# Setup of modulation and scan weights as a strand beside the first batches, one order per batch, and lighter GpSimd work

**Profiler page.** The page is one execution under the profiler, slowest core; times in us unless marked ns, Lnnn a source line. Parts: engine busy times, 40 slices in busy tenths (PEclk is TensorE's granted clock), DMA queues, the critical chain, the costliest instruction groups (busy, mean ns, idle before and its releaser), DMA issues.

```text
span 5014.9 us, 72865 instructions
## 1 busy us (share of the span) xinstructions
PE 3934.0 (78%) x25876; PEld 2538.3 (51%) x25876; DVE 4169.4 (83%) x5553; ACT 3671.2 (73%) x8614; POOL 4121.6 (82%) x1964
## 2 busy tenths in 40 slices
PE   5677778888878888888888888888888888888655
PEld 3544445555545555555555555555555555555333
DVE  5225788878888889888989999999999999999885
ACT  0235777667877778887778888888888888888754
POOL 0005888878989899988989999999999999999995
PEclk7777888878889899988989999999999999999866
DMA  4003443334433344444334444444444444444441
GB/s 111 9 6 75 99 110 86 77 86 92 105 94 79 93 104 102 95 103 101 89 85 103 101 110 104 98 111 104 109 96 90 99 105 102 101 106 102 104 99 39
DMA packets 321212, 462.24 MB, mean 92 GB/s; under 512 B 55457, under 2 KB 148777, under 8 KB 320845
## 3 DMA queue, kind: packets, MB, share of 16 engines
q1 hardware_dynamic: 320846, 457.58, 39.1%
HBM read 378.74 MB, written 78.20 MB: 91 GB/s over the span
## 4 chain that ended last, share of the span: by engine, by line
PE 25%; ACT 12%; DVE 12%; POOL 7%; issue 3%; DMA 1%; SPq 0%; POOLq 0%; DVEq 0%; ACTq 0%
PE ps L168 9%; POOL S_X L760 4%; ACT ps L701 4%; PE ps L371 3%; PE ps L390 3%; PE ps L795 3%; DVE ps L716 3%; DVE S_X L716 3%; POOL S_X L773 2%; DVE A_sm L428 2%; PE ps L158 2%; PE ps L399 1%; ACT A_ring L467 1%; DVE S_X L731 1%; PE ps L210 1%
## 5 line engine op out<-in xcount | busy, mean ns | idle before, releaser
L760 POOL TENSOR_TENSOR S_X<-S_slot,S_bc 128x1024 f32<-128x1024 f32 x1024 | 2395.9, 2360 | 108.9 <-PE ps L795 56.7
L701 ACT ACTIVATE ps<-S_slot,acol 128x256 f32<-128x256 f32 x4096 | 1731.3, 466 | 238.1 <-DVE S_X L731 186.2
L716 DVE TENSOR_TENSOR_SCAN ps<-ps,S_X 128x512 f32<-128x512 f32 x1024 | 1235.3, 1217 | 149.5 <-ACT ps L701 91.6
L773 POOL TENSOR_TENSOR S_X<-S_X,S_bc 128x1024 f32<-128x1024 f32 x512 | 1209.8, 2365 | 148.3 <-DVE S_X L716 145.7
L716 DVE TENSOR_TENSOR_SCAN S_X<-ps,S_X 128x512 f32<-128x512 f32 x1024 | 1221.6, 1207 | 64.8 <-ACT ps L701 61.0
L795 PE MATMUL ps<-S_X,sum 128*32 128x256 f32 x8192 | 659.5, 422 | 99.8 <-POOL S_X L773 92.3
L731 DVE TENSOR_TENSOR S_X<-ps,S_bc 128x512 f32<-128x512 f32 x1024 | 688.0, 681 | 23.0 <-DVE ps L716 1.4
L339 POOL TENSOR_TENSOR T_ke<-T_ke,T_xh 128x512 f32<-128x512 f32 x64 | 81.2, 1269 | 400.4 <-ACT T_xh L332 397.8
L795 PEld LDWEIGHTS ps<-S_X,sum 128*32 128x32 f32 x8192 | 203.1, 114 | 402.3 <-issue 184.6
L428 DVE TENSOR_REDUCE A_sm<-ps 128x4 f32<-128x1024 f32 x256 | 313.2, 1223 | 103.4 <-PE ps L371 95.6
L390 PE MATMUL ps<-A_qP,A_kP 32*128 32x256 f32 x2048 | 322.2, 436 | 83.1 <-ACT A_ring L467 44.6
(11 more groups left out here) (306 smaller groups left out, 7220.1 us busy)
## 6 DMA issues: line engine op xcount, KB each, us to landing
S_slot<-scr_dd SPq DMA_DIRECT2D x1024, 256.0 KB, 4.6
scr_dd<-C_dd SPq DMA_DIRECT2D x64, 1024.0 KB, 5.1
S_bc<-scr_bc SPq DMA_DIRECT2D x256, 256.0 KB, 5.5
C_mod<-scr_mod SPq DMA_DIRECT2D x32, 512.0 KB, 6.3
L_xin<-in_x SPq DMA_DIRECT2D x32, 256.0 KB
out_x<-xs SPq DMA_DIRECT2D x32, 256.0 KB, 5.4
T_gate<-scr_mod SPq DMA_DIRECT2D x32, 128.0 KB
set_wc<-in_L_cond_Wc SPq DMA_DIRECT2D x2, 1024.0 KB, 6.9
```

Source lines behind the costliest of these rows:

```text
L701: ins = a.activation(B["bank"][half_at(b, u, i)][:, n * T:(n + 1) * T], B["slot"][:, s, j, 0, :], ACT.Exp, scale=K.k["acol"][:, s, LINES * ...
L716: v.tensor_tensor_scan(line(x if u in ON_POOL else decay), line(decay), line(x), 0.0, ALU.mult, ALU.add).then_inc(S.scan.sem, 1)
L760: g.tensor_tensor(B["X"][:, u % RING], B["slot"][:, s, :, 1, :], rep(B["bc"][:, s, q, :], 1, LINES), ALU.mult).then_inc(S.b.sem, 1)
L773: g.tensor_tensor(B["X"][:, u % RING], B["X"][:, u % RING], rep(B["bc"][:, s, NQ + q, :], 1, LINES), ALU.mult).then_inc(S.cp.sem, 1)
```

**Timings so far.**

- median of 3 runs: 5025.66 us (5017.46 to 5047.12)
- the profiled execution: 5016.67 us, span 5014.9 us
- VectorE busy: 4169.4 us (83%)
- GpSimd busy: 4121.6 us (82%)
- TensorE busy, mean granted clock: 3934.0 us (78%), 0.881
- ScalarE busy: 3671.2 us (73%)

**Computes.**

```python
def L2(x, c, ...):                                   # x (32, 256, 256), c (32, 512)
    shift, scale, gate = split(silu(c) @ Wada.T + bada, 3)
    skip = ln(x, norm1_g, norm1_b) * (1 + scale[:, None, :]) + shift[:, None, :]
    h = ln(skip, norm2_g, norm2_b)
    mz, mx = h @ Wz.T + bz, h @ Wx.T + bx            # 512 channels
    z1 = ssm(mz @ Wc1.T + bc1, ...)                  # forward in time
    z2 = ssm(mz @ Wc2.T + bc2, ...)                  # backward in time
    out = ((z1 + z2) * silu(mx)) @ Wf.T + bf + skip
    return x + gate[:, None, :] * out

def ssm(u, Wdbc, Wdt, bdt, Alog, Dp):                # 16 states a channel
    dlt, Bm, Cm = split(u @ Wdbc.T, [64, 80])
    delta = softplus(dlt @ Wdt.T + bdt)
    h[t] = exp(-delta[t] * exp(Alog)) * h[t - 1] + delta[t] * u[t] * Bm[t]
    return sum_n(h[t] * Cm[t]) + u * Dp
```

**Modification.**

- The setup of the modulation (shift, scale, gate) and of all weights of the state-space layer leaves the setup block and becomes a strand W of TensorE, VectorE, ScalarE and the sync engine. It runs once, between the steps of the first layer of the first batches. It uses four PSUM banks in place of eight, and its tiles lie in the buffers of the scan, which nothing else uses yet. The state-space layer of batch 0 waits for its end.
- The setup block ends after the attention weights, the FiLM terms and the masks; its biases are stored ahead of the masks.
- The bias bf is added by TensorE as one more term of the product with Wf, ahead of the gate. GpSimd's addition of gate * bf and the fourth modulation row go.
- ON_POOL has 15 units of a batch where it had 16; the product with C of unit 31 moves to VectorE, in two halves.
- FIRST covers about the first two batches (265 letters for VectorE), and behind it one new TURN is repeated to the end.

The strand's steps are those of the old setup block with a yield between them. Shortened:

```diff
-ON_POOL = frozenset(range(1, UNITS, 2))
+ON_POOL = frozenset(range(1, UNITS - 1, 2))
...
+    sections["wf"] = slice(at, at + D)
+    return sections, at + D
...
 def c_pe(p, K, b):
     yield
+    if b == 0:
+        p.wait_ge(K.W.dve, K.W.done)
     p.wait_ge(S.act.sem, S.act.at(b, "xn1b"))
...
 def c_act(a, K, b):
...
     a.wait_ge(S.pe.sem, S.pe.at(b, "xT"))
+    if b == 0:
+        a.wait_ge(K.W.dve, K.W.done)
...
 def c_pool(g, K, b):
...
     g.wait_ge(S.pool.sem, S.pool.at(b, "r1"))
     g.tensor_tensor(xs, xs, x[:], ALU.add).then_inc(S.pool.sem, 1)
-    yield
-    g.wait_ge(S.pool.sem, S.pool.at(b, "r2"))
-    g.tensor_tensor(xs, xs, mo(3), ALU.add).then_inc(S.pool.sem, 1)
...
 def t_pe(p, K, b):
...
-        ins = matmuls(p, bk[:, t * D:(t + 1) * D], [(K.Sb["g"][:, b % 2, c, t * P:(t + 1) * P], k["wf"][:, c, :]) for c in range(KE)])
+        ins = matmuls(p, bk[:, t * D:(t + 1) * D], [(K.Sb["g"][:, b % 2, c, t * P:(t + 1) * P], k["wf"][:, c, :]) for c in range(KE)]
+                      + [(k["ones"][:, 0:P], k["bias"][:, K.at["wf"]])])
...
 def C_sp(q, K, b):
...
     if b:
-        q.wait_ge(S.pool.sem, S.pool.at(b - 1, "r3"))
+        q.wait_ge(S.pool.sem, S.pool.at(b - 1, "r1"))
+    else:
+        q.wait_ge(K.W.stored, 16)
     q.dma_start(B["mod"][:], K.scr["mod"][b].partition_broadcast(P)).then_inc(K.land["mod"].sem, 16)
...
-TURN = {
-    "PE": "STASATATSAASTATASATASCASCSTSSSSACSSCATSSLLCSLSALSLSLSSLSSLLSSCSLSTASAAAAASSCACCATASCACSACACATASSAS",
-    "Pool": "PSSSSSSSSCPSPSSPSSTPCCSPPCSCPSCSASSPSPSPSCPCPSSSSPSSLPSSSPS",
...
+FIRST = {
...
+    "SP": "LAWWALACCACCLsAsCCssSCSASCSCLStSsAsCCssSCSA",
+}
+TURN = {
+    "PE": "AAAAASCACSATACACACASTACSAASSTSASATASCTAATSATASTACASSCSASTSACTSASSSSCLSLLSCLSSASSLSLLSSLLSCSSLSTSAS",
+    "DVE": (
+        "PSPSSPPSSPPGLSACSSPSSPTTSTACSASPPASASASPASAPASSASPATTSPSGTSSTPSPCSSSSPPSSSPTSSTPTSSSPSPSSASPAGPSASSSPPSTLSSSPPSSLLSSPPSL"
+        "SSLSPPSGSSAPSSPLCLLSS"),
+    "ACT": (
+        "LLLSCSCCSCSSSASACSASSACASCTCSSSCSSCTSCSCCCASSCTSTASSASTASSATSATSSASSASCACSSASTSASSTTTSCTSSSCASSSSALSALSSCCASSCLASSLSSLSS"
+        "SLSLLCSCSSLSSL"),
+    "Pool": "SLSSCSPCCSSSSSCPSPSSCPSSSPCSPSPSSSPSSPTSSPSSSSPPSASPSPCSP",
+    "SP": "SCSCLStSsATsCCssSCSA",
+}
+ONCE = (w_pe, w_dve, w_act, w_sp)
...
+class ScanSetup:
+    def __init__(self, sem, Sb):
+        self.M = scan_setup_buffers(Sb)
+        self.pe, self.dve, self.act = sem("W_pe"), sem("W_dve"), sem("W_act")
+        self.got, self.stored, self.spread = {"scans": sem("W_ld")}, sem("W_stored"), sem("W_rows")
+        self.mark, self.names = {}, products_of_scans()
+        self.place = {n: i + 1 for i, n in enumerate(self.names)}
+    def bank(self, ps, name):
+        return ps[:, 4 + self.place[name] % 4, :]
+def w_dve(v, K, b):
+    Z, k = K.W, K.k
+    M, mark, t = Z.M, Z.mark, InTurn(v, Z.dve)
+    bank = lambda name: Z.bank(K.ps, name)
+
+    def evict(name, out, src, plus=None, scale=None):
+
+        t.ready().wait_ge(Z.pe, Z.place[name])
+        if plus is not None:
+            mark[name] = t.count(v.tensor_tensor(out, src, plus, ALU.add))
+        elif scale is not None:
+            mark[name] = t.count(v.tensor_scalar(out, src, scale, None, ALU.mult))
+        else:
+            mark[name] = t.count(v.tensor_copy(out, src))
+
+    for n in range(8):
+        yield
+        evict("wada%d" % n, M["wadaT"][:, n // 2, n % 2 * 384:(n % 2 + 1) * 384], bank("wada%d" % n)[:, 0:384])
...
+    for s in range(2):
+        q = str(s)
+        for i in range(KE):
+            yield
+            evict("wcT%d%s" % (i, q), M["wcT"][:, i, :], bank("wcT%d%s" % (i, q))[:, 0:E])
+        yield
+        evict("wdT" + q, M["wdT"][:], bank("wdT" + q)[:, 0:KE * (R + 2 * N)].rearrange("p (k r) -> p k r", k=KE))
+        yield
+        evict("wdt" + q, k["wdt"][0:R, s, :], bank("wdt" + q)[0:R, 0:E])
+        for i in range(KD):
+            yield
+            evict("wcz%d%s" % (i, q), k["wcz"][:, s, i, :], bank("wcz%d%s" % (i, q))[:, 0:E], scale=g2[:, i:i + 1])
+        for f in range(KE):
+            yield
+            evict("wczT%d%s" % (f, q), M["wczT"][:, f, :], bank("wczT%d%s" % (f, q))[:, 0:D])
...
+    Z.done = t.n
...
+def w_pe(p, K, b):
...
+    def free(name):
+        if Z.place[name] > 4:
+            p.wait_ge(Z.dve, mark[names[Z.place[name] - 5]])
...
+def w_sp(q, K, b):
...
+    q.wait_ge(Z.dve, Z.mark["mod"])
+    q.dma_start(K.scr["mod"], K.wa[0:NB, 0, 0:3, :]).then_inc(Z.stored, 16)
```

More of the change, by code:

```diff
@@ L101, in layers @@
                     act + FILM_ACT, ["h"])
-    pe, act, dve, pool = ["xT"], norm + [n + "b" for n in norm] + ["xT"], stat + [n + "b" for n in stat], ["m1", "m2", "r1", "r2", "r3"]
+    pe, act, dve, pool = ["xT"], norm + [n + "b" for n in norm] + ["xT"], stat + [n + "b" for n in stat], ["m1", "m2", "r1", "r2"]
     for s in "01":
@@ L1049 @@
-ONCE = ()
-def batches(e, K, make):
-    for b in range(1 if make in ONCE else NB):
-        yield from make(e, K, b)
-def program(e, K, engine):
-    work = {letter: batches(e, K, make) for letter, make in WORK[engine].items()}
-    for strand in work.values():
-        next(strand)
-    running, order = set(work), chain(FIRST[engine], cycle(TURN[engine]))
-    while running:
-        letter = next(order)
-        if letter in running and next(work[letter], "over") == "over":
-            running.remove(letter)
@@ L1074, in products_of_setup, with products_of_scans @@
 def products_of_setup():
     names = [L + m for L in ("L0", "L1", "L3") for m in "qkv"] + ["condT"]
[L1077 to L1078 removed]
+    return names + ["%sf%d" % (L, m) for L in ("L0", "L1", "L3") for m in range(4)] + ["mask%d" % m for m in range(3)]
+def products_of_scans():
+    names = ["wada%d" % n for n in range(8)] + ["ada%d" % m for m in range(3)]
@@ new lines, in scan_setup_buffers, with cut @@
+def scan_setup_buffers(Sb):
+    flat = {"X": Sb["X"][:].rearrange("p r j t -> p (r j t)"), "slot": Sb["slot"][:].rearrange("p s j a t -> p (s j a t)"),
+            "bc": Sb["bc"][:].rearrange("p s n t -> p (s n t)"), "g": Sb["g"][:].rearrange("p b c t -> p (b c t)")}
+    used = {n: 0 for n in flat}
+    def cut(where, rows, *shape, at=None):
+        size = math.prod(shape)
+        if at is None:
+            at = used[where]
+            used[where] += size
+        ap = flat[where][0:rows, at:at + size]
+        return ap if len(shape) == 1 else ap.rearrange("p (a b) -> p a b", a=shape[0])
+    M = {}
+    for s in "01":
+        M["wc" + s], M["wd" + s] = cut("X", P, KE, E), cut("X", R + 2 * N, E)
+    M["wx"], M["wz"], M["wf"] = cut("X", P, KE, D), cut("X", P, KE, D), cut("X", P, KD, E)
+    M["wada"], M["wcT"], M["wczT"] = cut("slot", P, 6, CE), cut("slot", P, KE, E, at=0), cut("slot", P, KE, D, at=KE * E)
+    for s in "01":
+        M["wdt" + s], M["al" + s] = cut("slot", P, KE, R), cut("slot", P, KE, N)
+    M["b2row"] = cut("slot", P, D)
+    M["wadaT"], M["tmp"], M["wDs"] = cut("bc", P, KE, 3 * D), cut("bc", P, KE, D, at=0), cut("bc", P, KD, E, at=2 * KE * D)
+    M["dprow0"], M["dprow1"] = cut("bc", P, E, at=KE * D), cut("bc", P, E, at=KE * D + E)
+    M["rows"], M["g2"], M["dp"], M["ones32"] = cut("bc", NB, 2, D), cut("bc", P, KD), cut("bc", P, 2, KE), cut("bc", 1, 32)
+    for n in ("bxc", "bz", "bzc", "bDs", "bc0", "bc1"):
+        M[n] = cut("bc", P, KE)
+    M["ada"], M["bada"], M["wdT"], M["condT"] = cut("g", NB, 3, D), cut("g", 1, 3 * D), cut("g", P, KE, R + 2 * N), cut("g", P, KE, NB)
@@ L1265, in _ @@
             mark["pcol"] = t.n
-            v.wait_ge(round1, 16)
-            split(lambda i: M["bparts"][:, i, :], M["rowsb"][:], M["back"][:])
-            mark["bparts"] = t.n
-            for n in range(8):
-                evict("wada%d" % n, M["wadaT"][:, n // 2, n % 2 * 384:(n % 2 + 1) * 384], bank("wada%d" % n)[:, 0:384])
-            ada, mod, rows = M["ada"], M["mod"], M["rows"]
-            for m in range(3):
-                evict("ada%d" % m, ada[:, m, :], bank("ada%d" % m)[0:NB, 0:D])
@@ L1435, in _ @@
                 load("conditions", M["bada"][:], line("L2_cond_bada"))
-                for n, name in enumerate(("norm1_g", "norm1_b", "bf")):
+                for n, name in enumerate(("norm1_g", "norm1_b")):
                     load("conditions", M["rows"][:, n, :], W["L2_cond_" + name].partition_broadcast(NB))
@@ L1457, in _ @@
             q.dma_start(M["rowsb"][:], scr["bias"].rearrange("(a n) -> a n", n=P)).then_inc(round1, 16)
+            q.wait_ge(vector, mark["bparts"])
+            q.dma_start(scr["bparts"].rearrange("i (a n) -> a i n", n=P), M["bparts"][:]).then_inc(round2, 16)
+            q.wait_ge(round2, 16)
+            q.dma_start(k["bias"][0:PARTS, :], scr["bparts"]).then_inc(stored, 16)
             q.wait_ge(vector, mark["mparts"])
@@ L1469, in _ @@
-            for s in range(2):
-                q.dma_start(M["dprow%d" % s], W["L2_cond_Dp%d" % (s + 1)].partition_broadcast(P)).then_inc(spread, 16)
-            q.wait_ge(spread, 16 * 2)
```

(173 more changed lines are left out.)

274 lines of the change are left out of this document (42 added, 232 removed).

**Outcome.** The edit saved 3.4% of the run time.

The kernel after takes 4863.24 us (median, 4854.03 to 4873.8) where the kernel before takes 5032.69 us in the same comparison: ratio 0.9664, 95% interval 0.9627 to 0.9702. The profiled execution took 4873.8 us, its span is 4872.1 us. The medians lie 169.4 us apart; the two profiled executions, 5016.67 and 4873.8 us, lie closer, as that of before is faster than its median and that of after slower.

The account below looks back on a forecast made before the run. The prediction took VectorE and GpSimd to bound the kernel together before, VectorE alone after. Batches 125 us, setup 40 us and end 5 us summed to 170 us off: 4855 us, between 4750 and 4970 us.

Parts of the forecast that it names:

- early batches are long though they hold the same work, and the single turn brings them down: First-layer results, third batch on: the single turn holds 136.5 us a batch against a mean of 140.8, 125 us off.
- VectorE alone then bounds a batch: Overlapped batches: VectorE's 128.9 us of work sets the length, 138 us at busy share 0.93, 136 us at 0.945.
- The late length of 136.5 us: Length of a batch that the single turn was to hold from the third batch on, against 140.8 us on average.
- The relief of GpSimd: Each batch: one C product (2.37 us) and one bias addition (1.27 us) leave GpSimd, 116 us in all.
- The setup term: Start: the moved setup part and the first batch's first layer run side by side, saving most of the shorter, 40 us.
- The end: Drain of the last two batches, GpSimd 95% busy: lighter GpSimd work there gives 5 us.
- The other side: Whole kernel: the single order makes VectorE wait (0.84 busy), 153 us a batch, some 5350 us; slower given 0.08.

**Why the prediction was right in its time, and which of its steps failed.**

The forecast was 4855 us and faster; the kernel took 4863.24 us against 5032.69 us, ratio 0.9664. The forecast sum was 125 us for the batches, 40 us for the setup and 5 us for the end, 170 us. The two traces show 105.8, 26.1 and 10.9 us, 142.8 us. That the medians differ by 169.4 us, so near to the sum, is in part luck: the profiled execution of before was faster than its median, that of after slower.

**The main cause.** The gain is in the early batches. Before, each engine followed an order that varied from batch to batch, on TensorE, VectorE and ScalarE until the first layer was at batches 16 to 19; batches 5 to 20 took 146.3 us each and those from batch 21 on 136.8 us. The change repeats one turn, made for the changed work, from the third batch, and batches 5 to 20 take 137.2 us, the late ones 136.9 us. Of the 142.8 us between the two profiled spans, 105.8 us lie between the first and the last result of the first layer. With the old order put back into the changed kernel, setup strand and lighter GpSimd work kept, it took 5052.49 us, 147.9 us a batch early and 140.0 us late: without the new order nothing is gained. With the new order alone in the kernel before, it took 4985.49 us, 37 us less than before. The early batches fell to 139.6 us, but the late ones rose to 140.2 us; one wait that came with it is VectorE's at the gate for the last C product, which GpSimd makes there (23.9 us in 11 batches, 7.7 after). With the setup strand and the bias on TensorE added to the new order, and that product still on GpSimd, it took 4962.89 us, 23 us less again. Moving the product to VectorE, in two halves, then gave the last 100 us. So the gain needs two things together, one turn repeated from the start and the last C product out of GpSimd's way to the gate; the setup is the small part. The old turn, too, ran its late batches in 136.8 us with the old work. Whether repeating that turn from the third batch would have gained as much, no run shows.

**The step "early batches are long though they hold the same work, and the single turn brings them down" held.** It had 125 us for it, from a mean of 140.8 us a batch and a late length of 136.5 us; measured were 105.8 us, from 140.8 to 137.4 us. The mean includes the batches at the start, which did not run at the steady length in either kernel (up to 259 us between two results before, up to 150 us after). Between the starts of batches 5 and 20 the gain was 135.6 us; in the five distances before that, 29.7 us were lost.

**The step "VectorE alone then bounds a batch" failed.** The prediction divided VectorE's work by a busy share that lighter GpSimd work would raise from 0.93 to 0.945. The share fell: 1382.97 of 1500 us is 0.922. Two instructions of 0.67 us more on VectorE in each batch left the time at 4863.75 us, so VectorE's work does not bound it. Nor does GpSimd's work: with the bias addition of 1.27 us back on GpSimd the kernel took 4862.79 us, and with a 16th C product of 2.37 us on GpSimd, put where it stood idle, 4860.02 us. The late length of 136.5 us was nearly right only because the old late length, 136.8 us, was near it from the start. The relief of GpSimd, counted at 3.6 us a batch, shortened no late batch.

**What bounds a batch instead lies at its turn, in waits between the queues.** With a 16th product on GpSimd again, but that of the last unit, the kernel took 4962.89 us. The product was ready 6.3 us behind the last scan instead of 1.2 us, and VectorE stood at the gate (31.1 us in 11 batches instead of 7.7). Not every wait there costs time: the two extra instructions on VectorE delayed the gate from 4.9 to 5.7 us and GpSimd's modulation waited 35.4 us in 11 batches instead of 11.5, at no cost. With the product two steps ahead on GpSimd the kernel took 4959.68 us, since TensorE's queue then stood at a projection that GpSimd now served later. With the product in its first place and the gate six steps later it took 5044.87 us, since TensorE's product behind the gate then came later and ScalarE waited for TensorE, 68.8 us in 11 batches. So moving the C product of unit 31 to VectorE did help, for where it stands and not for how much it weighs. Which single chain closes the turn, instruction by instruction, no run settled.

**The setup term was mis-sized.** 40 us were forecast; the first result came 26.1 us earlier. With all setup steps ahead of the first layer again, in the strand's four PSUM banks, that result came 34.5 us later than after, at 221.8 us, and the kernel took 4907.13 us. That is 8.4 us behind the old block's 213.4 us. The overlap is thus worth 34.5 us, and the strand itself costs some of it. The end gave 10.9 us where 5 were forecast.

**The other side** was that a single order fits worse than the varied one, at 153 us a batch. It did not come, yet the danger is real: with the last C product on GpSimd, the gate moved by six places took a batch from 140 to 143 us, and the old order, with a few steps changed for the new work, lost 3.2 us in each of its late batches.

**What to carry to other kernels.**

Where several in-order queues share a fixed order, look at the length of each batch over time before summing work: long batches in one stretch and short ones in another, with the same work, point to the order, and the short ones show what can be had. To have it, order and work have to fit each other: here the new order alone gave 37 us, the new work alone nothing, both 169 us. A busy share of 92 to 93% does not show that the engine bounds the time, and neither does a long wait; a small instruction added there tells in one run whether it costs anything. When work moves between engines, the place of the step can count more than its length: the same 2.37 us cost 100 us in all at the turn of the batch and nothing in an idle gap.

**What the runs showed of the hardware.**

One VectorE instruction changed its length with the order. The sum of the skip rows, which reads two tiles of SBUF (128x512), over the span: before, after, and in the kernel before with the order alone (ns min/median/max):

```profile
L826 DVE TENSOR_TENSOR xs<-xs,T_xh x32: 667/1972/2885, 580.2 to 4966.4; 128x512 f32<-128x512 f32 x32
```

```profile
L830 DVE TENSOR_TENSOR xs<-xs,T_xh x32: 692/1044/1066, 612.8 to 4822.2; 128x512 f32<-128x512 f32 x32
```

```profile
L826 DVE TENSOR_TENSOR xs<-xs,T_xh x32: 691/692/2716, 644.6 to 4938.9; 128x512 f32<-128x512 f32 x32
```

Where GpSimd runs an instruction when it starts (27, 30 and 2 of the 32 cases), its length is the time that this instruction still had, plus 0.55 us: 2.30 us left gave 2.85 us, 1.44 gave 1.98, 0.50 gave 1.05, and with GpSimd idle it was 0.67 to 0.69 us (correlation 0.99 or more over the 32 cases of each). Another VectorE instruction that reads two tiles of SBUF, on the tile C_dd of 128x1024, takes 1.2 us with GpSimd idle and does the same: in the trace of before, 1.03 us left gave 2.11 us and 2.07 gave 3.16. The Trainium skill ("GPSIMD Engine Reference", 1. Specifications) has GpSimd's SBUF interfaces shared with VectorE, with contention for VectorE instructions with two SBUF inputs. The traces agree: both instructions end a fixed time behind the end of GpSimd's. The half C products, whose state comes from PSUM, kept 0.68 us. This is busy time on the page and a wait in fact: the median of before counts 1.3 us of it in each batch and that of after 0.35 us, which is part of why VectorE's busy share fell.
